# First layer's edge sums: alternating half-windows over two column strips, and eight row buffers

**Profiler page.** The page is one execution under the profiler, slowest core; times in us unless marked ns, Lnnn a source line. Parts: engine busy times, 40 slices in busy tenths (PEclk is TensorE's granted clock), DMA queues, the critical chain, the costliest instruction groups (busy, mean ns, idle before and its releaser), DMA issues.

```text
span 3191.6 us, 60095 instructions
## 1 busy us (share of the span) xinstructions
PE 2421.8 (76%) x17774; PEld 1951.0 (61%) x17775; DVE 1531.1 (48%) x3488; ACT 849.1 (27%) x1301; POOL 1404.1 (44%) x1502
## 2 busy tenths in 40 slices
PE   3799999899999943999969994899702077777766
PEld 2677777688688832888858883233201076666654
DVE  5677667533211164333343333788793033333368
ACT  0088888645100042000010000344302000000045
POOL 3522222123000021122214445777777777777775
PEclk9899999999899975999989996899955555555578
DMA  5589999922888716888869996455436354444411
GB/s 155 147 255 292 296 292 292 306 72 68 253 282 283 250 42 198 269 268 266 269 196 284 290 292 183 126 140 136 140 92 181 106 137 105 106 108 107 108 32 29
DMA packets 437653, 594.58 MB, mean 186 GB/s; under 512 B 156263, under 2 KB 286516, under 8 KB 437046
## 3 DMA queue, kind: packets, MB, share of 16 engines
q1 hardware_dynamic: 254379, 386.03, 39.9%
q10 hardware_dynamic: 132995, 132.97, 13.4%
q0 software_dynamic: 50208, 74.70, 9.8%
HBM read 460.05 MB, written 133.83 MB: 186 GB/s over the span
## 4 chain that ended last, share of the span: by engine, by line
PE 41%; POOL 25%; issue 12%; DMA 12%; ACT 4%; DVE 4%; SPq 1%; ACTq 1%; DVEq 0%; POOLq 0%
POOL rows L956 24%; PE ps L1685 22%; DMA slices<-adjacency 3%; PE ps L1565 3%; PE ps L1556 2%; ACT wide L1183 2%; PE ps L1626 2%; ACT slices L1183 2%; DMA x_rows<-yb 2%; PE ps L1751 1%; PE ps L1840 1%; PE ps L1752 1%; DMA adjacency<-wide 1%; DMA rows<-x_rows,src_i 1%; PE ps L1722 1%
## 5 line engine op out<-in xcount | busy, mean ns | idle before, releaser
L956 POOL DMA_INDIRECT rows<-x_rows,src_i x832 | 833.7, 1002 | 255.9 <-issue 248.7
L1685 PE MATMUL ps<-slices,wide 128*128 128x250 f16 x7350 | 827.9, 271 | 43.1 <-DMA slices<-adjacency 43.0
L1685 PEld LDWEIGHTS ps<-slices,wide 128*128 128x128 f16 x7350 | 715.5, 98 | 131.3 <-issue 23.1
L1626 PE MATMUL ps<-sums_b,rows 128*128 128x57 f32 x800 | 195.1, 422 | 232.6 <-DMA rows<-x_rows,src_i 170.5
L1626 PEld LDWEIGHTS ps<-sums_b,rows 128*128 128x128 f32 x800 | 178.2, 328 | 249.2 <-issue 141.5
L991 POOL TENSOR_TENSOR ea_one<-ea,ones 128x64 f32<-128x64 f32 x250 | 125.7, 505 | 413.4 <-DMA ea<-in_edge_attr 374.0
L1565 PE MATMUL ps<-rows,sums_b 128*32 128x128 f32 x2000 | 279.6, 286 | 13.0 <-DMA ea<-in_edge_attr 7.6
L1626 PE MATMUL ps<-sums_b,slices 128*128 128x57 f32 x864 | 205.7, 418 | 72.4 <-DVE sums_b L2347 70.8
L2359 DVE TENSOR_TENSOR wide<-wide,ps 128x57 f32 x416 | 89.2, 214 | 337.3 <-PE ps L1626 308.5
L1565 PEld LDWEIGHTS ps<-rows,sums_b 128*32 128x32 f32 x2000 | 206.5, 114 | 62.5 <-issue 51.2
L1626 PEld LDWEIGHTS ps<-sums_b,slices 128*128 128x128 f32 x864 | 196.2, 332 | 74.0 <-DVE sums_b L2347 70.3
(11 more groups left out here) (388 smaller groups left out, 3545.9 us busy)
## 6 DMA issues: line engine op xcount, KB each, us to landing
slices<-adjacency SPq DMA_DIRECT2D x525, 437.5 KB, 5.4
rows<-in_edge_attr SPq DMA_DIRECT2D x250, 256.0 KB
adjacency<-wide ACTq DMA_DIRECT2D x91, 437.5 KB, 4.1
adjacency<-slices ACTq DMA_DIRECT2D x84, 437.5 KB, 3.7
x_of_edges<-rows SPq DMA_DIRECT2D x108, 256.0 KB, 2.2
slices<-x_of_edges ACTq DMA_DIRECT2D x108, 256.0 KB
rows<-x_rows,src_i POOLq DMA_INDIRECT x832
hT<-src_high ACTq DMA_DIRECT2D x52, 204.0 KB
```

The lines of the kernel that those rows point to most:

```text
L956: pool.indirect_dma_start(out=packed[i][:, c, :], out_offset=None, in_=table, in_offset=bass.IndirectOffsetOnAxis(ap=rows_of, axis=0)).the ...
L1626: mm = pe.matmul(ps_a[i][:, width * h:width * (h + 1)], of[:, n, :], weighted[:, i, n, :, :].rearrange("p h w -> p (h w)"), start=(c == 0) ...
L1685: mm = pe.matmul(ps_d[b], high_low[:, part, QS * s + q, :], slices[:, s, PN * q:PN * (q + 1)], start=(s == 0 and q == 0 and part == 0), st ...
```

**Old kernel.**

| what | before |
|---|---|
| time, median of 3 | 3199.54 us (3198.48 to 3201.18) |
| profiled execution | 3193.23 us, span 3191.6 us |
| granted TensorE clock, mean | 0.826 |
| TensorE busy | 2421.8 us (76%) |
| VectorE busy | 1531.1 us (48%) |
| GpSimd busy | 1404.1 us (44%) |
| ScalarE busy | 849.1 us (27%) |
| row products (L1565), 2000 instructions, two a product | 279.6 us busy, 286 ns each |
| feature products (L1568), 2000 instructions, two a product | 104.0 us busy, 185 ns each |

**Computes.**

```python
agg = jax.ops.segment_sum(edge_attr, receivers, num_segments=N_NODES)   # edge_attr_128: 106250 x 128
x = jnp.concatenate([agg, nodes], axis=1)
h = jax.nn.relu(x @ W1 + b1)
...
deg = jax.ops.segment_sum(jnp.ones((edge_attr.shape[0],), x.dtype), col, num_segments=n)
loop_attr = jax.ops.segment_sum(edge_attr, col, num_segments=n) / jnp.maximum(deg, 1.0)[:, None]   # edge_attr_16
```

**Modification.** A window's row products are cut into two halves of two products (`CH // 2`). The second half of the window before is run together with the first half of the present one, one product of each in turn; the two windows write different strips of 32 PSUM partitions. The feature products now come ahead of the row products, and a window is counted in `group_summed` when its second half is through, within the next window. After the last window its second half runs alone. The rows get eight buffers instead of four: the four new ones lie over buffers of later stages (`xb`, `ub`, `yb`) and a new one, so that some small tiles move (`win_at`, `goes`, `carry`). The 16-wide features keep their ring of four. SyncE starts loading after all constants are written.

```diff
+    RING_L = 2 * LB
...
+        rows_x = sb("rows_x", [P, CH * P])
+        more_rows = [a[:, :, :, :].rearrange("p s k f -> p (s k f)")[:, 0:CH * P] for a in (xb_p, ub_p, yb_p)] + [rows_x[:, :]]
+        rows_l = packed + [a.rearrange("p (c f) -> p c f", f=P) for a in more_rows]
...
+        def landed_l(i):
+            return rows_loaded[i] if i < RING else slice_in[i - RING]
...
             def load_window(w, i, first=False):
                 if not first:
-                    sp.wait_ge(group_summed, w - RING + 1)
+                    sp.wait_ge(group_summed, w - RING_L + 1)
                 sp.reg_load(win, win_at[0:1, bass.ds(w, 1)])
                 at = sp.snap(win, min_val=0, max_val=E - GE)
-                sp.dma_start(packed[i].rearrange("p c f -> p (c f)"), ea0[bass.ds(at, GE), :].rearrange("(p c) f -> p (c f)", c=CH)
-                             ).then_inc(rows_loaded[i], 16)
-                if not first:
+                sp.dma_start(rows_l[i].rearrange("p c f -> p (c f)"), ea0[bass.ds(at, GE), :].rearrange("(p c) f -> p (c f)", c=CH)
+                             ).then_inc(landed_l(i), 16)
+                if not (first and i < RING):
                     sp.wait_ge(ea_ready, w - RING + 1)
...
+            sp.wait_ge(consts, CONSTS)
+            for w in range(RING_L):
                 load_window(w, w, first=True)
...
-            def window(w, v, i, pair, s, t=None, n=0):
-
+            def rows_chunk(i, s, c):
+                return pe.matmul(ps_w[s][LO * i:LO * (i + 1), 0:P], onehot_l[i // 2][:, c, i % 2, :], rows_l[LB * s + i][:, c, :],
+                                 start=(c == 0), stop=(c == CH - 1))
+
+            def window(w, v, i, pair, s, t=None, n=0, first=False):
+
+                before, at = ((i - 1, s) if i else (LB - 1, 1 - s))
                 pe.wait_ge(onehot_ready, pair + 1)
-                pe.wait_ge(*arrived0(i, v))
-                to = ps_w[s][LO * i:LO * (i + 1), :]
-                for c in range(CH):
-                    pe.matmul(to[:, 0:P], onehot_l[i // 2][:, c, i % 2, :], packed[i][:, c, :], start=(c == 0), stop=(c == CH - 1))
                 pe.wait_ge(ea_ready, w + 1)
                 for c in range(CH):
-                    mm = pe.matmul(to[:, P:P + NSUM], onehot_l[i // 2][:, c, i % 2, :], ea_one[:, i, c, :],
-                                   start=(c == 0), stop=(c == CH - 1))
-                mm.then_inc(group_summed, 1)
+                    pe.matmul(ps_w[s][LO * i:LO * (i + 1), P:P + NSUM], onehot_l[i // 2][:, c, i % 2, :], ea_one[:, i, c, :],
+                              start=(c == 0), stop=(c == CH - 1))
+                pe.wait_ge(*arrived0(LB * s + i, v))
+                for c in range(CH // 2):
+                    if not first:
+                        mm = rows_chunk(before, at, CH // 2 + c)
+                        if c == CH // 2 - 1:
+                            mm.then_inc(group_summed, 1)
+                    rows_chunk(i, s, c)
                 if t is not None and n < NU:
                     unit(t, n)
...
+                for c in range(CH // 2, CH):
+                    mm = rows_chunk(1, 0, c)
+                mm.then_inc(group_summed, 1)
                 turn_agg(LBLOCKS - 2, 1)
```

More of the change, by code:

```diff
@@ L249, in gnn_stack @@
         missed = sb("missed", [P, NG])
-        xb = sb("xb", [TN, 2, TP, P])
-        yb = sb("yb", [TN, 2, TP, ROW3])
+        xb_p = sb("xb", [P, 2, TP, P])
+        yb_p = sb("yb", [P, 2, TP, ROW3])
+        xb, yb = xb_p[0:TN, :, :, :], yb_p[0:TN, :, :, :]
         zrb = sb("zrb", [P, 2, 2, TP, P])
@@ L255, in gnn_stack @@
         dst_left0 = zrb[:, :, :, :, :].rearrange("p n s k f -> p (n s k f)")[:, 0:NE]
-        ub = sb("ub", [TN, 2, TP, P])
+        ub_p = sb("ub", [P, 2, TP, P])
+        ub = ub_p[0:TN, :, :, :]
         xa = ub
-        win_at = ub[0:1, :, :, :].rearrange("p s k f -> p (s k f)")[:, 0:NLW].bitcast(I32)
+        rows_x = sb("rows_x", [P, CH * P])
+        more_rows = [a[:, :, :, :].rearrange("p s k f -> p (s k f)")[:, 0:CH * P] for a in (xb_p, ub_p, yb_p)] + [rows_x[:, :]]
+        rows_l = packed + [a.rearrange("p (c f) -> p c f", f=P) for a in more_rows]
+        assert len(rows_l) == RING_L == 2 * LB
         xT = sb("xT", [P, 2, PN])
@@ L286, in gnn_stack @@
         fused3 = sb("fused3", [P, HEADS, P])
+        win_at = fused3[0:1, :, :].rearrange("p h f -> p (h f)")[:, 0:NLW].bitcast(I32)
         v6 = sb("v6", [P, 2 * HEADS])
@@ L316, in gnn_stack @@
         ends = sb("ends", [P, 2, 2, 2 * HEADS])
-        goes = sb("goes", [2 * HEADS, 2, P])
-        carry = sb("carry", [2 * HEADS, 2, P + 1])
+        goes = xb_p[0:2 * HEADS, 0, :, :]
+        carry = rows_x[0:2 * HEADS, 0:2 * (P + 1)].rearrange("p (d n) -> p d n", d=2)
         start = sb("start", [P, 16])
@@ L505, in gnn_stack @@
         SETS_OF = ((1, 2), (3, 4), (5,), (0,))
+        def landed_l(i):
+            return rows_loaded[i] if i < RING else slice_in[i - RING]
         def arrived0(i, v):
-            return rows_loaded[i], 32 * (v + 1)
+            return landed_l(i), 32 * (v + 1)
         def arrived(i, u):
-            return rows_loaded[i], 32 * len(range(i, NLW, RING)) + 16 * (u + 1)
+            return rows_loaded[i], 32 * len(range(i, NLW, RING_L)) + 16 * (u + 1)
         def fetched(i, u):
@@ L599, in slices_in @@
         def slices_in(s, k):
-            return 16 * k * (NS + (2 if s == SL - 1 else 1))
+            before = 32 * len(range(RING + s, NLW, RING_L)) if s < RING_L - RING else 0
+            return before + 16 * k * (NS + (2 if s == SL - 1 else 1))
         lists = [wide_f[0:HR, 1024 * n:1024 * n + HJ * HE].bitcast(I32).rearrange("r (j e) -> r j e", e=HE) for n in range(2)]
@@ L694, in load_window @@
                 if not first:
-                    sp.wait_ge(group_summed, w - RING + 1)
+                    sp.wait_ge(group_summed, w - RING_L + 1)
                 sp.reg_load(win, win_at[0:1, bass.ds(w, 1)])
                 at = sp.snap(win, min_val=0, max_val=E - GE)
-                sp.dma_start(packed[i].rearrange("p c f -> p (c f)"), ea0[bass.ds(at, GE), :].rearrange("(p c) f -> p (c f)", c=CH)
-                             ).then_inc(rows_loaded[i], 16)
-                if not first:
+                sp.dma_start(rows_l[i].rearrange("p c f -> p (c f)"), ea0[bass.ds(at, GE), :].rearrange("(p c) f -> p (c f)", c=CH)
+                             ).then_inc(landed_l(i), 16)
+                if not (first and i < RING):
                     sp.wait_ge(ea_ready, w - RING + 1)
-                sp.dma_start(ea[:, i, :, :].rearrange("p c f -> p (c f)"), ea16[bass.ds(at, GE), :].rearrange("(p c) f -> p (c f)", c=CH)
-                             ).then_inc(rows_loaded[i], 16)
-            for w in range(RING):
+                sp.dma_start(ea[:, i % RING, :, :].rearrange("p c f -> p (c f)"), ea16[bass.ds(at, GE), :].rearrange("(p c) f -> p (c f)", c=CH)
+                             ).then_inc(landed_l(i), 16)
+            sp.wait_ge(consts, CONSTS)
+            for w in range(RING_L):
                 load_window(w, w, first=True)
[L707 to L711, removed]
+            with sp.Fori(1, NLW // RING_L) as v:
+                for i in range(RING_L):
+                    load_window(RING_L * v + i, i)
+            for w in range(NLW // RING_L * RING_L, NLW):
+                load_window(w, w % RING_L)
             miss = sp.alloc_register("sp_missing")
@@ L990, in features @@
                 pool.wait_ge(*arrived0(i, v))
-                pool.tensor_tensor(ea_one[:, i, :, 1:NSUM], ea[:, i, :, :], ones[:, 0:CH * EF].rearrange("p (c f) -> p c f", f=EF), ALU.mult).then_inc(ea_ready, 1)
+                pool.tensor_tensor(ea_one[:, i % RING, :, 1:NSUM], ea[:, i % RING, :, :], ones[:, 0:CH * EF].rearrange("p (c f) -> p c f", f=EF), ALU.mult).then_inc(ea_ready, 1)
             pool.wait_ge(consts, CONSTS)
@@ L1000, in _ @@
             for w in range(RING, 2 * RING):
-                features(w, 1, w % RING)
+                features(w, 0, w)
             pool.wait_ge(search_ready, 5)
@@ L1005, in _ @@
                 w = 2 * RING + n
[L1006 to L1011, removed]
+                features(w, w // RING_L, w % RING_L)
+            done = 2 * RING + 2 * WJ
+            whole = -(-done // RING_L)
+            for w in range(done, whole * RING_L):
+                features(w, w // RING_L, w % RING_L)
+            with pool.Fori(whole, NLW // RING_L) as v:
+                for i in range(RING_L):
+                    features(RING_L * v + i, v, i)
+            for w in range(NLW // RING_L * RING_L, NLW):
+                features(w, NLW // RING_L, w % RING_L)
             def zero_sums():
@@ L1587, in double_block @@
                     for i in range(LB):
-                        window(2 * LB * d + LB * s + i, 2 * d + s, i, 4 * d + 2 * s + i // 2, s, t, 2 * (LB * s + i))
+                        window(2 * LB * d + LB * s + i, d, i, 4 * d + 2 * s + i // 2, s, t, 2 * (LB * s + i),
```

(6 more changed lines are left out.)

**After the run.** New time over old: 1.0109, so slower.

| what | before | after |
|---|---|---|
| time, median | 3200.36 us (4 runs) | 3237.06 us (4 runs) |
| ratio to before, 95% interval | 1 | 1.0109 [1.0096, 1.0122] |
| span of the profiled execution | 3191.6 us | 3238.7 us |
| granted TensorE clock, mean | 0.826 | 0.814 |
| TensorE busy | 2421.8 us | 2370.9 us |

The kernel became slower by 36.7 us in the medians. The two profiled executions lie further apart, by 47.1 us: the one of before is faster than the median of its kernel, the one of after is the slowest of its four. Of these 47.1 us the sums take 39.3.

A forecast was written before the change was run, and what follows sets the result against it. Between about 160 and 620 us TensorE, ScalarE and the DMA engines were taken as nearly full together. Gains of 16 us there, 5 before and 3 in the tail sum to 24 us, 3199.5 to 3176; 8 in 10 between 3153 and 3195.

The forecast's parts named there:

- Products of two column strips overlap: First layer's sums: a window's four row products fall from 0.90 to 0.45 us if strips overlap fully; without overlap, unchanged.
- The 26.9 us that ScalarE waits for adjacency products nearly go: Middle of the sums, 170 to 600 us: shorter row products ahead of adjacency products save ScalarE say 24 us of waiting.
- The stores land later: Middle of the sums: stores meet more reads, so ScalarE's 48.6 us store wait grows by perhaps 8 us, leaving 16 gained.
- The granted clock stays at 1.00: Middle of the sums, about 160 to 620 us: granted clock given as 1.00, with no term for a change.
- Lead-in 5 us and tail 3 us gained: 40 windows before the middle stage: perhaps 5 of 18 us gained; last ten windows, fed eight ahead: perhaps 3 us.
- The rival, 25 us slower at 3225 us: Sums: no strip overlap, later count delays one-hot rows and edge features 0.1 us in 250 windows; slower overall given 0.09.

**Why the prediction missed.**

The forecast was 24 us faster, 3176 us; the change made the kernel slower by 36.7 us (ratio 1.0109 [1.0096, 1.0122]).

**Main cause.** A window's sums are counted one window later, and ScalarE, which has the copy of a block's sums (four windows) at a fixed place in its program, waits for that count. In the middle of each of the 25 turns (eight windows, with two units of adjacency products behind each of the first seven on TensorE) the count now comes behind two more adjacency units and the next window, some 2.5 us later (in one turn of the trace the block's last row products end at 449.0 us, the window itself ran until 446.5). So ScalarE stands for about 0.5 us with a finished unit ready, and TensorE then about 0.9 us for ScalarE. That this is the main cause is shown from both sides. With the late count but no overlap of products the kernel was as slow (1.0113 [1.0083, 1.0144]); it was a somewhat harder case, as ScalarE's wait in the middle was 0.94 us there. With the change whole and only that copy moved behind one more unit it was at 1.0023 [1.0009, 1.0037], so 0.86 of the lost 1.09% was gone. A turn fell by 1.54 us: 0.85 us of it in the stretch of copies, where the wait was, and 0.69 in the time that the last store takes to land, and why the landing follows was not isolated. With eight buffers and the old order the kernel was at 0.999 [0.9979, 1.0001], so the buffers are not to blame.

**Second cause.** The faster row products leave TensorE idle while ScalarE waits for a turn's last store, for 2.57 us in that turn; shortly behind this the granted clock falls to 0.50 (1.2 GHz) for about 3.4 us, and over the stage it is 0.91 where it was 1.00. With that idle time filled by products that nothing uses the clock was 1.00, a turn fell from 20.77 to 19.67 us, and the ratio was 1.0045 [1.003, 1.0061]. The two gains overlap (0.86 and 0.64 of 1.09%). With both, copy moved and idle time filled, the ratio was 0.9988 [0.9979, 0.9998]: together they account for the whole loss.

Step by step:

- *Products of two column strips overlap, and a window's rows take 0.45 us instead of 0.90.* Right: eight instructions start within 0.46 us, and a window with its features takes 0.81 us instead of 1.23, a gain of 0.42. The Trainium skill, "TensorE: Matmul & The Clock Gate", section "Part 3: Packing small matmuls", has products in distinct column groups run concurrently, and the trace agrees.
- *The 26.9 us that ScalarE waits for adjacency products nearly go, 24 us gained.* This step failed. Between 170 and 600 us they fell to 17.7 us, and 32.6 us of waiting for the block sums appeared. The late count was thought of, but only as a count half a window later that delays one-hot rows and edge features by 0.1 us a window; it comes a whole window and two units later, and the copy of the block, whose wait is on the very count that moves, was not followed through ScalarE's order. Even with both causes removed, when that wait was 3.5 us, the total moved by 0.12%: what the copies won (14.17 us instead of 14.88) the store wait took (4.53 instead of 3.93).
- *The stores land later, and ScalarE's wait for them, 48.6 us, grows by 8 us.* That wait grew by 11.3 us, to 59.9, near the forecast; but this is luck in part, since the copy that waits at a turn's end now takes a share of the same time. From the last store of a turn to the next turn's first copy it took 5.05 us instead of 3.93, which is 26 us over the 23 turns between the first and the last of these stores. It goes with the bunching of stores: the last four of a turn are spaced 2.09, 2.04 and 1.71 us behind a gap of 3.48, where they were spaced 2.47, 2.45 and 1.78 behind a gap of 2.65. With the copy moved the gap is 2.46 and the landing 4.36 us. But with the late count and no overlap the gap is 4.02, the spacing is as close, and the landing is 4.39, so the bunching alone doesn't set it; and with eight buffers and the old order, the spacing as before, it was 4.24. What else sets it wasn't isolated.
- *The granted clock stays at 1.00.* This was taken for granted, and failed: 0.91. It fell to 0.50 in 18 stretches between 190 and 590 us, in which there are some 20 turns. The sum priced less TensorE work as time gained and had no term for what the idle time does to the clock.
- *Lead-in 5 us and tail 3 us gained.* Nearly right: 3.9 and 4.0 us, in one profiled execution of each kernel.
- *The rival, 25 us slower at 3225 us, with the strips not overlapping and one-hot rows and features held up.* Its sign was right and its mechanism was not: the strips do overlap, and between 170 and 600 us TensorE waits for no one-hot rows that the profile shows, and for features 3.6 us in 17 waits.

**What to carry to other kernels.**

Where a product is split so that its end moves into the next round, list every wait on its semaphore and find each waiter's next instruction in program order: here the one that mattered was a copy of 0.3 us whose place in ScalarE's program stood one unit too early. Less work on an engine that shares a loop with another is gain only for what the other still waits for; look at what it will idle behind, and price that idle time with the clock that follows it. A move of one line in a neighbour can be worth more than the change itself: here it gave back 0.86%, while the change with both causes removed gained 0.12%. So test the change with its waiters moved along before it is given up.

**What the runs showed of the hardware.**

- In the trace TensorE starts products of different column strips out of program order. With four instructions of one strip and then four of the other in the program, the starts came in turn, 0.01 and 0.10 us apart, and the kernel's time (3235.82 us) was that of the alternating source.
- GpSimd's copy of the features took 903 ns in the mean instead of 505, with the same instruction. Between 170 and 600 us its idle time before it is now ended by TensorE's row products (257.7 us), where it was mostly ended by its own load (299.7 of 337.2 us), and in the first two lines below it starts along with VectorE's one-hot of the adjacency keys. Timeline of the kernel after:

```profile
438.15 1.17 DVE L2235 TENSOR_TENSOR hT<-iota_k,early_w 128x1960 f16<-128x1960 f16 x1
438.18 1.32 POOL L1003 TENSOR_TENSOR ea_one<-ea,ones 128x64 f32<-128x64 f32 x1 [1.14 <-PE ps L1576]
...
454.09 0.32 POOL L1003 TENSOR_TENSOR ea_one<-ea,ones 128x64 f32<-128x64 f32 x1 [0.69 <-PE ps L1576]
454.15 0.54 DVE L2272 TENSOR_TENSOR sums_b<-slot_of_w,iota_k 128x256 f32<-128x256 f16 x1 [0.93 <-PE ps L1576]
```

  Started 0.03 us behind a VectorE instruction it takes 1.32 us, started 0.06 us ahead of one 0.32. The Trainium skill, "SBUF — State Buffer", section "Who interferes with whom", has a VectorE instruction with two SBUF inputs contend with a GpSimd instruction that reads SBUF; these rows agree. It cost little here: between 170 and 600 us TensorE's weight loads waited for it 3.6 us in 17 waits.
